# Two images of the dense expert network ahead of the edge columns, and edge values in a PSUM bank

## The chip, the core and the metric

The kernel runs on one core of a Trainium2 chip. The metric is the device time of one execution in microseconds, the median of several runs. Five engines work side by side: PE (TensorE, matrix products), DVE (VectorE), ACT (ScalarE), POOL (GpSimd) and SP (SyncE, which here issues DMAs); they meet only at semaphores.

## What is computed

The reference is a chain of six blocks on eight images of 32 x 32 tokens with 128 features: retention, a quantized convolution, a gated window sum, a routed expert network, window attention, and a graph attention that gates a small dense expert network. The change lies in the last block, with edits in the block before it that only load data early. Cut to what matters (M = 8192 tokens in use, 524288 edges drawn over 32768 nodes, 4 heads, 4 experts):

```python
h = (x_flat @ W_gat).reshape(M, HEADS, NUM_EXPERTS)
a_src, a_dst = (h * att_src).sum(-1), (h * att_dst).sum(-1)
e = leaky_relu(a_src[src] + a_dst[dst], 0.2)
ee = exp(e - segment_max(e, dst)[dst])
alpha = ee / (segment_sum(ee, dst)[dst] + 1e-16)
agg = segment_sum(h[src] * alpha[:, :, None], dst) + b_gat
scores = layernorm(agg).reshape(M, HEADS, NUM_EXPERTS).mean(1)
topk_s, topk_i = top_k(scores, 2); w = softmax(topk_s)
for ei in range(NUM_EXPERTS):                     # dense: every token, every expert
    g = where(topk_i == ei, w, 0.0).sum(-1)
    out += g[..., None] * (gelu(x @ W1[ei] + b1[ei]) @ W2[ei] + b2[ei])
```

The scatter (segment sums over target nodes) doesn't need the experts, and the experts don't need the scatter until the gates are known.

## The kernel before

Each engine has a program written out by hand; the order on an engine is the order of the text, and waits on semaphores tie the engines together. The edges have been sorted per partition in an earlier stage, so that only the first columns (one edge per partition) hold edges that count; the number of these, `plain`, is a value of the data, and in this data 320 columns are worked.

**Edge columns.** A chunk is 16 columns, a turn two chunks. For a chunk, POOL's `fetch` (line 903) issues 32 gathers with indices on chip: per column one for the source's record (20 words) and one for the target's (4 words). They land in `srcrec` and `dstrec`, two slots, even and odd chunks. DVE's `prepare` (lines 2386 to 2393) splits the keys and makes two one-hot tables by comparison: `ohl` (16 columns x 128, line 2390) and `oha` (16 x 64, line 2392). `attend` (lines 2397 to 2403) makes the scores, ACT's `edge_weights` (line 1735) their exp, and `weigh` (lines 2406 to 2412) the 20 values of each edge in `vals`; at its end `index` writes the gather indices for the chunk two ahead, which lets POOL's next but one fetch go. Per column DVE's `spread_columns` (line 2418) multiplies `oha` with `vals` into one of four buffers `rh` of 1280 words, and PE's `edge_column` (line 1385) multiplies `ohl` with that buffer and adds it up in PSUM banks 0 to 2 (6 matmuls in the trace, as an f32 product is two). DVE waits for PE four columns back (semaphore `scattered`); PE waits for DVE's column (`spread`). In a chunk DVE does 12 columns, then `prepare` and `attend` for the next chunk, then the other 4, then `weigh` for the next.

**Experts.** Per image 32 products on PE, `expert_part` (lines 1361 to 1377): for each of 4 experts and 2 halves two products of the first layer (`m1`, line 1370, banks 4 and 5) and two of the second (`m2`, line 1376, banks 6 and 7). ACT makes the Gelu (line 1744) between them and adds the bias after them (line 1749); SP stores the result (line 740). In the kernel before PE does one edge column and one expert part in turn: turn b carries image b. Eight turns carry the eight images (`IMAGES`), the rest of the turns columns alone.

**Start of the stage.** SP stores the records of the last image, waits for them (`rec_out`, line 728), then loads `rlast`, `m1`, `m2` and `select12` (lines 729 to 731, semaphore `w4_in`) and two normalized images (line 734). DVE waits for all four of `w4_in` before its first index, PE before its first column. The whole edge stage has PSUM bank 3 as an accumulator for counts of leftover chunks, which this data doesn't use; `vals` (two slots) and the key parts `kflt` lie in SBUF.

**Image loop before it.** Window attention, image by image; POOL gathers 16 row blocks per image at line 888, while DVE (lines 2309, 2317) and PE (lines 1301, 1310) do projection and attention of the image before. Nothing of it is changed; rows of it are read for what they show of the engines.

## Time and profile before

| | |
|---|---|
| median of 3 runs | 4155.36 us (4153.04 to 4157.29) |
| the profiled execution | 4138.02 us, its span 4136.2 us |
| PE busy | 3004.3 us (73%) |
| DVE busy | 2733.4 us (66%) |
| ACT busy | 1725.7 us (42%) |
| POOL busy | 1652.6 us (40%) |
| TensorE's granted clock, mean | 0.834 of full speed |

The profile is one execution, recorded instruction by instruction. All durations below are from it. "Idle before" is the time in which an engine stood still just before an instruction, and behind the arrow stands what the trace gives as its end: another engine's instruction, a DMA, "issue" (nothing that the trace shows) or "remote" (a signal without a visible sender). A matmul's end is modelled. Windows are counted from the start of the span.

### The profile page before, as it was taken

The numbers are of one execution on the slowest core, as the hardware profiler recorded it, in microseconds if no ns is written. First come the engines' busy times: TensorE is split into PE (matmuls) and PEld (weight loads), VectorE is DVE, ScalarE is ACT, GpSimd is POOL, SyncE is SP. The second block draws the span as 40 slices with busy tenths as digits, with TensorE's granted clock in tenths as the row PEclk, the third lists the DMA queues.
The fourth block names the chain that finished last, engine by engine and source line by source line (L and its number), as shares of the span: only waits on it lengthen the run. The fifth ranks groups of instructions, "written<-read, shape, count | busy, mean of one in ns | idle before, by whom it ended". The sixth has DMA issues, their size and how long they took to land.

```text
span 4136.2 us, 50285 instructions
## 1 busy us (share of the span) xinstructions
PE 3004.3 (73%) x13840; PEld 1460.9 (35%) x13840; DVE 2733.4 (66%) x3869; ACT 1725.7 (42%) x3342; POOL 1652.6 (40%) x1280
## 2 busy tenths in 40 slices
PE   0798998888984663776226677665289999999728
PEld 0222222222221232665114444443145555555302
DVE  2677877877864787999955555554156666667557
ACT  0587877787883562554114434333022222221000
POOL 0211211111100355999331111111758888888810
PEclk9999999999996765999655666666699999999858
DMA  6543244235401122766200000101011111111015
GB/s 227 148 123 93 82 128 128 50 109 143 123 11 61 57 75 89 234 212 206 84 26 27 26 26 26 37 26 32 7 26 32 29 32 32 29 27 14 4 52 193
DMA packets 247328, 319.15 MB, mean 77 GB/s; under 512 B 52300, under 2 KB 183436, under 8 KB 246680
## 3 DMA queue, kind: packets, MB, share of 16 engines
q1 hardware_dynamic: 217496, 296.77, 23.6%
q0 software_dynamic: 29696, 20.97, 3.4%
q14 instruction: 99, 0.81, 0.1%
q8 instruction: 37, 0.61, 0.1%
HBM read 170.95 MB, written 146.67 MB: 77 GB/s over the span
## 4 chain that ended last, share of the span: by engine, by line
POOL 23%; PE 16%; issue 15%; DVE 9%; ACT 2%; another core or an unknown queue 2%; DMA 2%; SPq 0%; DVEq 0%; POOLq 0%; ACTq 0%
POOL arena L903 17%; POOL arena L871 5%; PE banks L1263 3%; PE banks L1325 2%; PE banks L1276 1%; DVE arena L2317 1%; DVE mx L2319 1%; POOL sorted_dram L858 1%; DVE arena L2269 1%; DVE arena L2040 1%; DVE arena L2326 1%; PE banks L1310 1%; PE banks L1231 1%; PE banks L1335 1%
## 5 line engine op out<-in xcount | busy, mean ns | idle before, releaser
L1385 PE MATMUL banks<-arena 128*128 128x512 f32 (+1 forms) x1920 | 744.3, 529 | 111.0 <-DVE arena L2418 72.0
L2418 DVE TENSOR_TENSOR arena<-arena 128x1280 f32<-128x1280 f32 x320 | 471.5, 1490 | 346.3 <-PE banks L1385 262.7
L1385 PEld LDWEIGHTS banks<-arena 128*128 128x128 f32 x1920 | 370.3, 193 | 554.6 <-issue 476.3
L903 POOL DMA_INDIRECT arena<-dst_dram,edges_now x336 | 411.8, 1226 | 102.4 <-issue 102.4
L903 POOL DMA_INDIRECT arena<-src_dram,edges_now x336 | 407.9, 1214 | 99.5 <-issue 98.0
L1976 DVE TENSOR_TENSOR keys<-banks,arena 128x512 f32<-128x512 f32 x512 | 317.5, 681 | 111.2 <-PE banks L956 70.2
L1976 DVE TENSOR_TENSOR arena<-banks,arena 128x512 f32<-128x512 f32 x512 | 317.8, 681 | 88.2 <-PE banks L956 66.1
L1557 ACT ACTIVATE arena<-arena 128x512 f32<-128x512 f32 x512 | 285.6, 618 | 147.6 <-PE banks L979 77.5
L871 POOL TENSOR_TENSOR arena<-arena 128x256 f32<-128x256 f32 x144 | 338.8, 2387 | 20.4 <-ACT arena L1690 20.2
L2221 DVE TENSOR_TENSOR keys<-keys 128x2048 f32<-128x2048 f32 x132 | 340.1, 2616 | 2.3
L956 PE MATMUL banks<-arena 96*128 96x512 bf16 x1024 | 287.9, 395 | 49.7 <-DVE arena L1976 40.2
L1557 ACT ACTIVATE keys<-keys 128x512 f32<-128x512 f32 x512 | 279.2, 616 | 84.8 <-PE banks L979 83.6
L780 POOL TENSOR_TENSOR pool_spare<-pool_spare 128x1 f32<-128x1 f32 x54 | 22.3, 412 | 638.1 <-DVE work L2298 406.0
L802 POOL TENSOR_TENSOR work<-work,keys 128x512 f32<-128x512 f32 x32 | 41.0, 1282 | 549.8 <-ACT keys L1493 549.8
L956 PEld LDWEIGHTS banks<-arena 96*128 96x128 bf16 x1024 | 81.1, 98 | 354.9 <-DVE arena L1976 145.8
L1744 ACT ACTIVATE arena<-banks,mb 128x512 f32<-128x512 f32 x128 | 87.9, 687 | 275.3 <-PE banks L1370 195.6
L1749 ACT ACTIVATE keys<-banks,mb 128x512 f32<-128x512 f32 x64 | 44.0, 688 | 378.1 <-PE banks L1376 265.3
L792 POOL TENSOR_TENSOR keys<-keys 128x512 f32<-128x512 f32 x32 | 40.7, 1272 | 356.9 <-DVE keys L1883 356.9
L1583 ACT ACTIVATE work<-work 128x512 f32<-128x512 f32 x32 | 20.2, 630 | 371.2 <-DVE work L2014 367.9
L1239 PE MATMUL banks<-arena 128*128 128x128 f32 x584 | 104.2, 302 | 95.3 <-POOL arena L871 95.3
L1376 PE MATMUL banks<-arena 128*128 128x512 f32 x256 | 132.8, 601 | 50.8 <-ACT arena L1744 50.8
L1231 PE MATMUL banks<-arena 128*128 128x128 f32 x1152 | 156.3, 279 | 3.3 <-issue 2.1
(390 smaller groups left out, 5725.2 us busy)
## 6 DMA issues: line engine op xcount, KB each, us to landing
sorted_dram<-zeros SPq DMA_DIRECT2D x8, 8192.0 KB, 27.1
arena<-in_w SPq DMA_DIRECT2D x150, 384.0 KB, 4.1
arena<-parts_dram SPq DMA_DIRECT2D x192, 128.0 KB, 4.9
experts_dram<-keys SPq DMA_DIRECT2D x64, 256.0 KB
keys<-experts_dram SPq DMA_DIRECT2D x8, 2048.0 KB, 8.5
parts_dram<-nodes SPq DMA_DIRECT2D x16, 768.0 KB, 3.3
slot_out_dram<-arena SPq DMA_DIRECT2D x40, 256.0 KB, 4.4
arena<-sorted_dram SPq DMA_DIRECT2D x150, 64.0 KB, 3.4
```

The lines of the kernel that those rows point to most:

```text
L871: pool.tensor_tensor(slot_hid[:, j % RING], slot_silu[:, j % RING], slot_up[:, j % RING], ALU.mult)\
L903: pool.indirect_dma_start(to[:, s, t, :], None, table[:, :], bass.IndirectOffsetOnAxis(edges_now[:, s, n, t:t + 1].bitcast(U32), 0)).then_ ...
L956: pe.matmul(banks[:, j, :], k_st[0:STACK, head, a * P:(a + 1) * P], q_st[0:STACK, head, halves(qh)], start=True, stop=True).then_inc(score ...
L1231: last = pe.matmul(banks[:, 2 + j % 2, n * P:(n + 1) * P], staged[:, j, n * P:(n + 1) * P], xgt[:, j % RING, :], start=True, stop=True)
L1239: last = pe.matmul(banks[:, 4 + j % 2, 0:C], slot_hid[:, j % RING, n * P:(n + 1) * P], staged[:, j, 2 * HIDDEN + n * C:2 * HIDDEN + (n + 1 ...
L1263: last = pe.matmul(banks[:, bank, 0:NB], count_low[:, r, :, t], count_high[:, r, :, t], start=start and t == 0, stop=stop and t == CHUNK - ...
L1376: pe.matmul(banks[:, 6 + i % 2, :], m2[:, e, c, :], mh[:, 2 * (i % 2) + c, :], start=(c == 0), stop=(c == CHUNKS - 1)).then_inc(m_out, 1)
L1385: last = pe.matmul(banks[:, bank, 0:part.shape[1]], ohl[:, s, t, :], part, start=False, stop=False, skip_group_check=True)
L1557: act.activation(a_slots[r % 2][:, j, :], p_slots[r % 2][:, j, :], ACT.Abs).then_inc(absolute, 1)
L1976: dve.tensor_tensor(p_slots[r % 2][:, j, :], banks[:, j, :], table[:, PER_GROUP * g + j, at:at + HALF], ALU.mult).then_inc(masked, 1)
L2221: dve.tensor_tensor(vo[:, t], vi[:, 0], vi[:, 1], ALU.max if t else ALU.min).then_inc(sort_step, 1)
L2418: dve.tensor_tensor(rh[:, t % RH], oha[:, s, t:t + 1, :].broadcast_to([P, VALS, NB]), vals[:, s, t, :].unsqueeze(2).broadcast_to([P, VALS, ...
```

## The change

`LEAD = 2`: the products of images 0 and 1 are written out ahead of the first edge column on PE, and ACT's part of them (with the exp for chunk 0 in the middle of image 1). The loop then runs three pairs of turns; turn t does its columns with the products of image t + 2. Turns 6 and 7 are written out with columns alone. `vals` becomes one slot, in bank 3 behind the 64 count columns, and the key parts lie behind it as `key_now`; bank 3 is zeroed once with a finished product and no longer takes part in the closing one. Since `vals` has one slot, DVE waits for its own last spread of a chunk before it weighs the next. `m1` and `m2` are loaded ahead of the image loop; the first two normalized images are loaded as soon as they are stored, ahead of the wait for the records; `w4_in` counts two loads, not four. PE waits for the copy of the bound (`bound_step` 5), as that copy reads bank 7.

```diff
@@ -71,6 +71,7 @@
 REST = -(-(COLS // CHUNK - COUNTED) // TURNS)
 assert TURNS * TURNS * CHUNK == COLS and TURNS // AHEAD == IMAGES
 FFN_AT = CHUNK - 4
+LEAD = 2
 LAST_SRC = NODES - 1
 KEY_BASE = 0x20000000
 CLASS_BIT = 26
@@ -458,7 +459,7 @@
         G = carve([("m1", EXPERTS2 * HIDDEN), ("m2", EXPERTS2 * CHUNKS * C), ("mh", 4 * HALF), ("select", GE * P // 2),
                    ("rh", RH * VALS * NB), ("srcrec", AHEAD * CHUNK * VALS), ("dstrec", AHEAD * CHUNK * GH),
                    ("ohl", AHEAD * CHUNK * P), ("oha", AHEAD * CHUNK * NB), ("ez", 4 * CHUNK * GH),
-                   ("vals", AHEAD * CHUNK * VALS), ("rlast", VALS),
+                   ("rlast", VALS),
                    ("gsc", 8 * NB * GE), ("gst", 4 * NB), ("gates", (NB + 2 * BLOCKS) * GE),
                    ("dispT", L), ("gates8", 3 * BLOCKS * PARTS * GE), ("scaled_pair", 2 * HALF)])
         m1 = G["m1"].rearrange("p (e n) -> p e n", e=EXPERTS2)
@@ -477,7 +478,8 @@
         oha = G["oha"].rearrange("p (s t n) -> p s t n", s=AHEAD, t=CHUNK)
         rh = G["rh"].rearrange("p (s f n) -> p s f n", s=RH, f=VALS)
         ez = G["ez"].rearrange("p (s t n) -> p s t n", s=4, t=CHUNK)
-        vals = G["vals"].rearrange("p (s t n) -> p s t n", s=AHEAD, t=CHUNK)
+        vals = banks[:, 3, NB:NB + CHUNK * VALS].rearrange("p (t n) -> p t n", t=CHUNK)
+        key_now = banks[:, 3, NB + CHUNK * VALS:NB + CHUNK * (VALS + 2)].rearrange("p (s t) -> p s t", s=2)
         na = G["oha"][:, 0:6 * NB * GH].rearrange("p (s b h) -> p s b h", s=6, h=GH)
         nb = G["ohl"].rearrange("p (s b f) -> p s b f", s=4, f=GF)
         rlast = G["rlast"]
@@ -719,19 +721,23 @@
                 sp.dma_start(dst_dram[bass.ds(b * L, L), :].rearrange("(k p) n -> p k n", p=P),
                              now[:, :, VALS:VALS + GH]).then_inc(rec_out, 16)
 
+            for dst, name in ((m1, "m1"), (m2, "m2")):
+                sp.dma_start(dst, t_in[name]).then_inc(w2_in, 16)
             sp.dma_start(x_next, image(last_dram, 0)).then_inc(x2_in, 16)
             with sp.Fori(0, IMAGES - 1) as b:
                 sp.wait_ge(ln_src, b * 2 + (IMAGES + 1))
                 sp.dma_start(x_next, image(last_dram, b + 1)).then_inc(x2_in, 16)
                 store_last(b)
             store_last(IMAGES - 1)
+            def load_norm(b, s):
+                sp.dma_start(xn_pair[s], image(norm_dram, b)).then_inc(x3_in[s], 16)
+
+            sp.wait_ge(turn2_out, 32 * IMAGES + 32)
+            for s in range(2):
+                load_norm(s, s)
             sp.wait_ge(rec_out, 32 * IMAGES)
             sp.dma_start(rlast, src_dram[LAST_SRC:LAST_SRC + 1, :].broadcast_to([P, VALS])).then_inc(w4_in, 16)
-            for dst, name in ((m1, "m1"), (m2, "m2"), (select_in, "select12")):
-                sp.dma_start(dst, t_in[name]).then_inc(w4_in, 16)
-
-            def load_norm(b, s):
-                sp.dma_start(xn_pair[s], image(norm_dram, b)).then_inc(x3_in[s], 16)
+            sp.dma_start(select_in, t_in["select12"]).then_inc(w4_in, 16)
 
             def store_experts(b):
                 for i in range(STEPS2):
@@ -740,9 +746,6 @@
                     sp.dma_start(experts_dram[bass.ds(b, 1), e, :, halves(h)].rearrange("a p n -> p (a n)"),
                                  expert_out[:, i, :]).then_inc(expert_stored, 16)
 
-            sp.wait_ge(turn2_out, 32 * IMAGES + 32)
-            for s in range(2):
-                load_norm(s, s)
             with sp.Fori(0, IMAGES // 2 - 1) as pair:
                 for s in range(2):
                     store_experts(pair * 2 + s)
@@ -1350,15 +1353,15 @@
             pe.matmul(banks[:, 7, 256:256 + GH], ones[0:GH, :], diag4, start=True, stop=True).then_inc(bound_step, 1)
 
             pe.wait_ge(zero_ready, 2)
-            for n in range(4):
+            pe.matmul(banks[:, 3, 0:NB], zeros16[:, 0:P], zeros16[:, 0:NB], start=True, stop=True, skip_group_check=True)
+            for n in range(3):
                 last = pe.matmul(banks[:, n, :], zeros16[:, 0:P], zeros16[:], start=True, stop=False,
                                  skip_group_check=True)
-                if n == 2:
-                    last.then_inc(scattered, RH)
+            last.then_inc(scattered, RH)
             pe.wait_ge(cnt_step, 3)
             plain, valid = (pe.value_load(counts_int[0:1, n:n + 1], min_val=0, max_val=COLS) for n in range(2))
 
-            def expert_part(n, b, s):
+            def expert_part(n, b, s, pair):
 
                 i, part = divmod(n, 2 * CHUNKS)
                 h, e = divmod(i, EXPERTS2)
@@ -1386,12 +1389,19 @@
                                      stop=False, skip_group_check=True)
                 last.then_inc(scattered, 1)
 
-            pe.wait_ge(w4_in, 16 * 4)
-            with pe.Fori(0, IMAGES // 2) as pair:
+            pe.wait_ge(w2_in, 16 * (LOOP2_DMAS + 2))
+            pe.wait_ge(bound_step, 5)
+            for b in range(LEAD):
+                for n in range(AHEAD * CHUNK):
+                    expert_part(n, b, b, 0)
+            with pe.Fori(0, (IMAGES - LEAD) // 2) as pair:
                 for s in range(2):
                     for n in range(AHEAD * CHUNK):
                         edge_column(n, pair * 2 + s)
-                        expert_part(n, pair * 2 + s, s)
+                        expert_part(n, pair * 2 + (s + LEAD), s, pair + 1)
+            for turn in range(IMAGES - LEAD, IMAGES):
+                for n in range(AHEAD * CHUNK):
+                    edge_column(n, turn)
             with pe.Fori(0, TURNS - 1) as outer:
                 with pe.If((outer + 1) * (TURNS * CHUNK) < plain):
                     with pe.Fori(0, TURNS // AHEAD) as inner:
@@ -1404,8 +1414,8 @@
                     with pe.Fori(0, TURNS) as inner:
                         c = outer * TURNS + inner
                         with pe.If((COUNTED + c) * CHUNK < valid):
-                            count_chunk(COUNT_GROUP - 1, COUNTED + c, 3, False, False)
-            for n in range(4):
+                            count_chunk(COUNT_GROUP - 1, COUNTED + c, 3, False, True)
+            for n in range(3):
                 last = pe.matmul(banks[:, n, :], zeros16[:, 0:P], zeros16[:], start=False, stop=True,
                                  skip_group_check=True)
             last.then_inc(acc_done, 1)
@@ -1734,8 +1744,7 @@
                 act.wait_ge(edge_step, c * 2 + 1)
                 act.activation(ez[:, 2], ez[:, 0], ACT.Exp).then_inc(edge_step, 1)
 
-            edge_weights(0)
-            with act.Fori(0, IMAGES) as b:
+            def experts(b, weights):
                 for i in range(STEPS2):
                     e = i % EXPERTS2
                     for c in range(CHUNKS):
@@ -1748,10 +1757,15 @@
                         act.wait_ge(expert_stored, b * (16 * STEPS2) + 16)
                     act.activation(expert_out[:, i, :], banks[:, 6 + i % 2, :], ACT.Identity, bias=mb2[:, e:e + 1])\
                         .then_inc(expert_ready, 1)
-                    if i == 2:
-                        edge_weights(b * AHEAD + 1)
-                    if i == 6:
-                        edge_weights(b * AHEAD + 2)
+                    if i in weights:
+                        edge_weights(weights[i])
+
+            for b in range(LEAD):
+                experts(b, {4: 0} if b else {})
+            with act.Fori(0, IMAGES - LEAD) as turn:
+                experts(turn + LEAD, {2: turn * AHEAD + 1, 6: turn * AHEAD + 2})
+            for c in range((IMAGES - LEAD) * AHEAD, IMAGES * AHEAD):
+                edge_weights(c + 1)
             with act.Fori(0, TURNS - 1) as outer:
                 with act.If((outer + 1) * (TURNS * CHUNK) < plain):
                     with act.Fori(0, TURNS // AHEAD) as inner:
@@ -2369,8 +2383,9 @@
             go(dve.tensor_reduce(bound4, banks[0:GH, 7, 0:P], AX.X, ALU.max))
             dve.tensor_scalar(diag4, ident[0:GH, 0:GH], bound4, None, ALU.mult).then_inc(bound_step, 1)
             dve.wait_ge(bound_step, 4)
-            go(dve.tensor_copy(bound[:, 1, :], banks[:, 7, 256:256 + GH]))
-            dve.wait_ge(w4_in, 16 * 4)
+            dve.tensor_copy(bound[:, 1, :], banks[:, 7, 256:256 + GH]).then_inc(bound_step, 1)
+            dve.wait_ge(bound_step, 5)
+            dve.wait_ge(w4_in, 16 * 2)
 
             def leaky(out, z):
                 return dve.scalar_tensor_tensor(out, z, 0.2, z, ALU.mult, ALU.max)
@@ -2386,11 +2401,11 @@
             def prepare(c, s, go):
 
                 go(split_keys(kint, bass.ds(c * CHUNK, CHUNK), go))
-                go(dve.tensor_copy(kflt, kint))
+                go(dve.tensor_copy(key_now, kint))
                 go(dve.tensor_tensor(ohl[:, s], iota128.unsqueeze(1).broadcast_to([P, CHUNK, P]),
-                                     kflt[:, 0].unsqueeze(2).broadcast_to([P, CHUNK, P]), ALU.is_equal))
+                                     key_now[:, 0].unsqueeze(2).broadcast_to([P, CHUNK, P]), ALU.is_equal))
                 go(dve.tensor_tensor(oha[:, s], iota64.unsqueeze(1).broadcast_to([P, CHUNK, NB]),
-                                     kflt[:, 1].unsqueeze(2).broadcast_to([P, CHUNK, NB]), ALU.is_equal))
+                                     key_now[:, 1].unsqueeze(2).broadcast_to([P, CHUNK, NB]), ALU.is_equal))
 
             def attend(c, s, landed, go):
 
@@ -2405,8 +2420,8 @@
             def weigh(c, s, go):
 
                 dve.wait_ge(edge_step, c * 2 + 2)
-                go(dve.tensor_copy(vals[:, s, :, GF:VALS], ez[:, 2]))
-                dve.tensor_tensor(vals[:, s, :, 0:GF].rearrange("p t (h e) -> p t h e", h=GH),
+                go(dve.tensor_copy(vals[:, :, GF:VALS], ez[:, 2]))
+                dve.tensor_tensor(vals[:, :, 0:GF].rearrange("p t (h e) -> p t h e", h=GH),
                                   srcrec[:, s, :, 0:GF].rearrange("p t (h e) -> p t h e", h=GH),
                                   ez[:, 2].unsqueeze(3).broadcast_to([P, CHUNK, GH, GE]), ALU.mult).then_inc(vals_made, 1)
                 dve.wait_ge(vals_made, c + 1)
@@ -2416,7 +2431,7 @@
                 for t in columns:
                     dve.wait_ge(scattered, c * CHUNK + (t + 1))
                     dve.tensor_tensor(rh[:, t % RH], oha[:, s, t:t + 1, :].broadcast_to([P, VALS, NB]),
-                                      vals[:, s, t, :].unsqueeze(2).broadcast_to([P, VALS, NB]), ALU.mult).then_inc(spread, 1)
+                                      vals[:, t, :].unsqueeze(2).broadcast_to([P, VALS, NB]), ALU.mult).then_inc(spread, 1)
 
             def edge_turn(turn):
                 go = Chain(dve, vecC, turn, VECC)
@@ -2426,11 +2441,13 @@
                     prepare(c + 1, after, go)
                     attend(c + 1, after, turn * (32 * CHUNK) + 32 * CHUNK * (s + 1), go)
                     spread_columns(c, s, range(FFN_AT, CHUNK))
+                    dve.wait_ge(spread, turn * (AHEAD * CHUNK) + (s + 1) * CHUNK)
                     weigh(c + 1, after, go)
                 go.close()
 
             for c in range(AHEAD):
                 index(c, c, once)
+            dve.wait_ge(scattered, RH)
             prepare(0, 0, once)
             attend(0, 0, 32 * CHUNK, once)
             weigh(0, 0, once)
```

## Rows read from the trace of the kernel before

**Rows 1.** Edge stage by stretch: start:end length, PE PEld DVE ACT POOL, PEclk, DMA, GB/s
```profile
2870.00:3015.00 145.00, 30.99 (x61) 14.00 (x60) 20.15 (x29) 4.46 (x7) 96.24 (x99) 0.59 0.12 21
3015.00:3764.70 749.70, 749.70 (x1992) 378.73 (x1991) 468.01 (x475) 182.49 (x242) 588.78 (x484) 1.00 0.15 30
3764.70:3958.80 194.10, 146.26 (x385) 75.70 (x383) 111.98 (x117) 5.56 (x8) 146.17 (x110) 0.87 0.09 5
3958.80:4136.20 177.40, 97.80 (x237) 32.49 (x236) 119.86 (x236) 13.61 (x22) 0.00 (x0) 0.70 0.38 142
```

**Rows 2.** Timeline of PE, turn 7: start us, us, engine, line, operation
```profile
3734.66 2.31 PE L1385 MATMUL banks<-arena 128*128 128x512 f32 x6
...
3737.67 2.31 PE L1385 MATMUL banks<-arena 128*128 128x512 f32 x6
```

**Rows 3.** Groups of DVE by line: busy us, mean ns, idle before
```profile
L2418 DVE TENSOR_TENSOR arena<-arena 128x1280 f32<-128x1280 f32 x312 | 459.8, 1490 | 297.6 <-PE banks L1385 262.7 <-remote 27.9 <-issue 7.0
...
L2568 DVE TENSOR_TENSOR arena<-keys,banks 128x512 f32<-128x512 f32 x64 | 41.6, 679 | 20.6 <-PE banks L1432 16.0 <-DMA keys<-experts_dram 4.6
...
L2577 DVE TENSOR_TENSOR arena<-arena 128x512 f32<-128x512 f32 x32 | 22.1, 692 | 1.1
```

**Rows 4.** Timelines of POOL and DVE in turn 4, side by side
```profile
3401.12 1.45 POOL L903 DMA_INDIRECT arena<-dst_dram,edges_now  x1 [0.30 <-issue]
3400.26 1.49 DVE L2418 TENSOR_TENSOR arena<-arena 128x1280 f32<-128x1280 f32 x1 [1.51 <-PE banks L1385]
...
3405.88 2.54 POOL L903 DMA_INDIRECT arena<-src_dram,edges_now  x1 [0.30 <-issue]
3405.31 2.29 DVE L2390 TENSOR_TENSOR arena<-arena 128x2048 f32<-128x2048 f32 x1
```

**Rows 5.** Timeline of POOL, the starts of fetches 18 and 19
```profile
3787.27 0.48 POOL L780 TENSOR_TENSOR pool_spare<-pool_spare 128x1 f32<-128x1 f32 x1
...
3838.79 0.21 POOL L780 TENSOR_TENSOR pool_spare<-pool_spare 128x1 f32<-128x1 f32 x1
```

**Rows 6.** Timeline of PE, 16 columns without products
```profile
3791.30 34.64 PE L1385 MATMUL banks<-arena 128*128 128x512 f32 x96 [0.63 <-issue]
```

**Rows 7.** Timelines of POOL, PE and DVE, image loop, one projection
```profile
2241.88 0.95 POOL L888 DMA_INDIRECT arena<-slot_out_dram,arena  x1 [0.30 <-issue]
...
2249.39 0.94 POOL L888 DMA_INDIRECT arena<-slot_out_dram,arena  x1 [0.30 <-issue]
2247.91 1.95 PE L1301 MATMUL banks<-wqkv,arena 128*128 128x128 f32 x16
2249.07 0.69 DVE L2309 TENSOR_TENSOR arena<-banks,bv 128x512 f32<-128x512 f32 x1 [6.27 <-PE banks L1301]
2251.72 0.69 DVE L2309 TENSOR_TENSOR arena<-banks,bv 128x512 f32<-128x512 f32 x1 [1.96 <-remote]
```

**Rows 8.** Timeline of DVE, the same place in images 0, 5 and 7
```profile
2159.88 0.69 DVE L2309 TENSOR_TENSOR arena<-banks,bv 128x512 f32<-128x512 f32 x1 [2.14 <-remote]
...
2619.89 0.69 DVE L2309 TENSOR_TENSOR arena<-banks,bv 128x512 f32<-128x512 f32 x1 [1.72 <-remote]
...
2804.61 1.51 DVE L2309 TENSOR_TENSOR arena<-banks,bv 128x512 f32<-128x512 f32 x2 [7.18 <-PE banks L1301]
```

**Rows 9.** Timelines of DVE, PE and POOL at the start of the edge stage
```profile
2940.53 1.49 DVE L2418 TENSOR_TENSOR arena<-arena 128x1280 f32<-128x1280 f32 x1 [7.70 <-remote]
2961.53 1.49 DVE L2418 TENSOR_TENSOR arena<-arena 128x1280 f32<-128x1280 f32 x1 [19.51 <-issue]
2983.93 1.49 DVE L2418 TENSOR_TENSOR arena<-arena 128x1280 f32<-128x1280 f32 x1 [20.91 <-issue]
...
3012.67 2.08 PE L1376 MATMUL banks<-arena 128*128 128x512 f32 x2 [45.53 <-ACT arena L1744]
...
3004.07 0.95 POOL L903 DMA_INDIRECT arena<-dst_dram,edges_now  x1 [0.31 <-issue]
```

**Rows 10.** Timeline of DVE, the first index of the edge stage
```profile
2879.11 0.17 DVE L2382 TENSOR_SCALAR edges_now<-keys 128x16 int32<-128x16 int32 x1 [9.03 <-DMA arena<-in_select]
```

## The prediction

> **What bounds the kernel now.** I read the busy time by stretch first, then the groups by line inside the edge stage, then the engines' timelines. The edge stage is everything after 2870 us and falls into four stretches [rows 1]: 145.0 us at its start in which PE works 31.0; 749.7 us (turns 0 to 7, each edge column followed by one expert product) in which PE never rests; 194.1 us (turns 8 and 9, columns alone) with PE at 146.3; and 177.4 us after the last column, which the change does not touch. Up to 2870 us only the issue of two weight loads moves.
>
> In the second stretch PE runs 1992 matmuls, eight to a column with its product, so 249 pairs in 749.7 us: 3.01 us each [rows 1], which is also the distance of two columns in the timeline [rows 2], and 48.2 us for a chunk of 16. Without products 16 columns take 34.64, 2.165 each [rows 6]; a product is thus 0.85 on PE. PE bounds the stretch, but POOL is nearly as full: 588.8 us of work and 484 pauses of 0.30 are 734 of 749.7 [rows 1, 4]. In the third stretch POOL bounds: from one fetch of 32 gathers to the next are 51.5 us [rows 5] against PE's 34.6.
>
> Why POOL is that slow: a gather takes 0.94 us, and with its pause 1.25 [rows 7]; a fetch would be 32 x 1.25 = 40, 40.4 with the hand-over. Beside a DVE instruction that reads two SBUF operands it takes 1.45, beside the one-hot comparison 2.54 [rows 4]: it ends 0.82 us after that DVE instruction.
>
> **The change part by part.**
>
> PSUM operands. The spread (1.49 us [rows 3], 320 columns) and the two comparisons of a chunk take their second operand from bank 3. Their own price stays: 679 ns with one PSUM operand against 692 without, for 512 elements [rows 3], so 0 to -13 ns each, at most -5 us in all, and DVE is hidden behind PE. I take 0. What changes is POOL. The row to read is the bias addition from a bank at 2249.07: the gather that starts at 2249.39, inside it, still takes 0.94 [rows 7]. So I take it that the 32 gathers of a fetch run back to back at 1.25. Bounds for a fetch: 40.4 (no stall) and 51.5 (all stalls stay). The Trainium skill (SBUF — State Buffer, section "SBUF: two separate sides") says the same: the shared port pair is held by a DVE instruction with two SBUF inputs against a GpSimd instruction that reads SBUF. By that rule alone the result is rival A.
>
> Lead of two images. 2 x 32 products x 0.85 = 54 us leave turns 0 to 7 (now only 0 to 5 carry products, those of the image two ahead) and go in front of the first column. They lie in the idle 114 us of the first stretch; with that cover gone they cost 54 on the path. Four turns instead of two now run without products.
>
> Loads. m1 and m2 go ahead of the image loop; the two normalized images go ahead of the wait for the records, and the last small loads queue behind them on SP as they did behind m1 and m2. DVE stood 9.03 us on the old order [rows 10]: 0 to 9 gained, I take 3, as the bytes in front are the same but leave earlier (POOL's first fetch at 2877). The first x load, which m1 and m2 pass on SP's queue, could be late by as much; I take 0, since that stage's first gathers and the sorting before them lie over it. PE now waits for m1, m2 and the bound copy; behind that wait stand only the products, and DVE's first columns need PE's zero matmul, which is done before it. ACT, busy 182.5 of 749.7 [rows 1], keeps up with the lead.
>
> Smaller edits. weigh now waits for DVE's own last spread (bank 3 holds one chunk, not two): 0 to 1.5 us (one spread) x 20 chunks, I take 0.1 each; behind it on DVE stands the next chunk's first column, but where PE or POOL bounds it is off the path. One zero matmul less: 0. ACT does exp number 0 inside the lead, after 13 of 16 experts: DVE's first weigh stands behind that, and with it the third fetch.
>
> **What comes in its place.** PE's signals arrive late while gathers run unbroken. DVE gets PE's first half of a projection at once, at 2249.07; the second half is done on PE at 2249.86, but DVE starts on it only at 2251.72, while POOL is in a run of gathers that began at 2241.88 [rows 7]. Such a gap, 1.56 to 3.57 us, stands in all seven images that have gathers at that place (five marked "remote", first and last of these in [rows 8]); the eighth has no gathers, and both halves run through in 1.51 [rows 8]. Seven gathers at 1.25, about 9 us, go by before it. The large case is the first stretch: with fetches 0 to 2 unbroken, DVE's columns start at 2940.53, 2961.53 and 2983.93, one in 22.4 us; PE stands 45.5 us until 3012.67; all flows once the last gather, of 3004.07, is out [rows 9]. In turns 0 to 7 the same gathers, spread to 1.25 and 1.75 in turn by the DVE stalls [rows 4], delay nothing. So the stalls that the change removes are the gaps that PE's signals use. My forecast: after the change every fetch is a run of 32, 9 us of it free and 31 starved. A box in the Trainium skill (VectorE: DVE Perf Modes, section "The TRN2 errata") warns that a high rate of semaphore increments from one engine can deadlock another; the rows show delay, and whether it is the same thing no run here shows.
>
> **The sum (starved).** The lead starts at 2877: 10 products in 9 us, some 7 by trickle until fetch 1 ends at 2958 (71 us, two or so in 22.4, one each for the two layers), the other 47 in 40 us, to 2999. Fetch 2 goes out at 2991, after the exp, so chunk 0 is starved from 3000 to 3032 and has about 4 columns by then: 12 x 3.01 more, end 3068. Chunks 1 to 11: a fetch starts with each chunk; 3 columns in the free 9 us, 3 to 4 in the starved 31, then 9 x 3.01 = 27, and 2 for PE's clock after the rest (granted 0.59 in the first stretch against 1.00 in the second [rows 1]): 40.4 + 27 + 2 = 69.4 each, 763, to 3831. Chunks 12 to 18: one hand-off to a column and four buffers, so 11 columns by the fetch's end, 5 x 2.165 = 11, and 2: 53.4 each, 374, to 4205. Chunk 19 has no fetch beside it: 37, to 4242. Before, the last column ended at 3958.8 [rows 1]: +283. The profiled run of 4138.0 becomes 4421. The median of the runs stands 17.3 above that profiled run; I carry it along: 4155.4 + 283 = **4438**. Ends: two columns fewer in a starved stretch, 79 and 60 a chunk, +441, 4597; signals that trickle as in the seven images, 2 to 4 us late, four columns left instead of nine, 53 and 44 a chunk, +37, 4193.
>
> **Rivals.**
> A, unlocked and not starved (faster). The lead ends at 2877 + 54 + 4 for the clock = 2935 under fetches 0 and 1; 12 x 48.2 = 578, to 3513; fetches 14 to 20 follow on each other, 7 x 40.4 = 283, to 3796; the last four columns, 4 x (1.49 + 2.165) = 15, to 3811: -148, **4007**. For it: PE's floor of 320 x 2.165 + 256 x 0.85 = 911 us fits. Against: the seven images of rows 8, and rows 9. It decides where 32 gathers at 1.25 leave PE's signals alone.
> B, starved in the lead only, because attend and weigh still read SBUF twice and break the later runs: A with its columns from 2999, 64 later: -84, **4071**. Against: these instructions are short beside the comparison that makes the 2.54.
> C, the PSUM operand does not unlock POOL: lead as in the forecast, then 2999 + 12 x 48.2 + 8 x 51.5 = 3989, +31, **4186**. For it: rows 7 have an addition of 512, not a broadcast operand of 1280.
>
> **How the numbers follow.** Forecast 0.56, A 0.25, B 0.10, C 0.09. 0.2% is what a measurement of this kernel can tell from no change. Faster: A and B, 0.35. Within 0.2%: 0.02, the low edge of the forecast. Slower: the rest, 0.63. The likeliest case alone has 4193 to 4597; so that no more than 2 in 10 is left out, the range goes down to A: 4000 to 4600.
>
> **What would show it.** Gathers of the edge stage at a mean of 0.95 us show the unlocking; 1.2 and more show C. Spreads marked "remote" or "issue" with many us of idle before them, and PE below 0.8 busy in turns 0 to 5, are the forecast; PE never at rest there, with 40.4 per fetch, is A; a lead of 120 us with a clean stage behind it is B. The forecast falls if the late signals of rows 9 came from the first pass through the loops and not from unbroken gathers.

## The result, and the profile after

The changed kernel takes 4457.8 us (median of 10 runs, 4437.6 to 4472.0) against 4150.6 us for the kernel before beside it: 1.0744 times the time, 95% interval 1.0720 to 1.0767. The profiled execution took 4438.4 us, 300.4 more than that of before. The forecast was 4438, by PE's late signals.

The groups of the profile page, with busy time, mean ns of one instruction, idle time before it and what ended that:

```profile
L1388 PE MATMUL banks<-arena 128*128 128x512 f32 (+1 forms) x1920 | 790.4, 560 | 169.2 <-DVE arena L2433 130.7
L2433 DVE TENSOR_TENSOR arena<-arena,banks 128x1280 f32<-128x1280 f32 x320 | 465.2, 1484 | 648.1 <-remote 406.2
...
L783 POOL TENSOR_TENSOR pool_spare<-pool_spare 128x1 f32<-128x1 f32 x54 | 15.4, 286 | 1077.5 <-DVE edges_now L2398 637.4
L906 POOL DMA_INDIRECT arena<-src_dram,edges_now x336 | 317.4, 945 | 105.7 <-issue 105.7
L906 POOL DMA_INDIRECT arena<-dst_dram,edges_now x336 | 317.0, 943 | 102.4 <-issue 102.4
...
L1758 ACT ACTIVATE keys<-banks,mb 128x512 f32<-128x512 f32 x64 | 44.0, 687 | 536.0 <-remote 327.3
```

All 672 gathers of the edge stage now take 0.94 us, as in the image loop [rows 7] and no longer 1.45 to 2.54 [rows 4]. POOL became faster and then waited: 637.4 us for DVE's next index. DVE's spread kept its 1.48 us [rows 3], but stood idle 648.1 us before it instead of 297.6, of these 406.2 for a signal without a visible sender. ACT waits for the same kind of signal (327.3). PE's own waiting (169.2 us before its columns, most of it for DVE) follows from DVE's.

The same stage by stretch, cut at the boundaries of this run (columns as in [rows 1]): the lead, chunk 0, chunks 1 to 11, chunks 12 to 19, the tail.

```profile
2881.90:3004.50 122.60, 71.44 (x126) 25.85 (x125) 11.43 (x16) 34.62 (x50) 67.99 (x74) 0.74 0.16 40
3004.50:3063.70 59.20, 44.02 (x109) 21.21 (x108) 24.14 (x27) 10.16 (x14) 23.30 (x27) 0.88 0.13 30
3063.70:3815.00 751.30, 572.27 (x1409) 278.73 (x1408) 321.76 (x331) 119.32 (x165) 334.41 (x364) 0.87 0.10 21
3815.00:4264.40 449.40, 325.39 (x789) 161.67 (x787) 233.15 (x240) 4.71 (x11) 212.58 (x230) 0.84 0.07 4
4264.40:4436.60 172.20, 89.87 (x235) 29.91 (x235) 119.45 (x236) 13.61 (x22) 0.00 (x0) 0.73 0.39 146
```

Eleven chunks with products take 751.3 us, 68.3 each, where they took 48.2 [rows 1]; PE works 0.76 of the stretch, POOL 334 us of it. One of these chunks, by the timelines of POOL, DVE and PE:

```profile
3132.07 0.96 POOL L906 DMA_INDIRECT arena<-src_dram,edges_now  x1 [0.48 <-issue]
...
3170.79 0.94 POOL L906 DMA_INDIRECT arena<-dst_dram,edges_now  x1 [0.30 <-issue]
3199.84 0.19 POOL L783 TENSOR_TENSOR pool_spare<-pool_spare 128x1 f32<-128x1 f32 x1 [28.10 <-DVE edges_now L2398]
...
3141.89 1.49 DVE L2433 TENSOR_TENSOR arena<-arena,banks 128x1280 f32<-128x1280 f32 x1 [1.52 <-PE banks L1388]
3148.96 1.49 DVE L2433 TENSOR_TENSOR arena<-arena,banks 128x1280 f32<-128x1280 f32 x1 [5.59 <-PE banks L1388]
3163.69 1.49 DVE L2433 TENSOR_TENSOR arena<-arena,banks 128x1280 f32<-128x1280 f32 x1 [13.24 <-remote]
3177.00 5.68 DVE L2433 TENSOR_TENSOR arena<-arena,banks 128x1280 f32<-128x1280 f32 x4 [11.83 <-remote]
...
3145.55 2.31 PE L1388 MATMUL banks<-arena 128*128 128x512 f32 x6
...
3148.56 2.31 PE L1388 MATMUL banks<-arena 128*128 128x512 f32 x6
```

PE finishes two columns at 3147.86 and 3150.87; DVE, which needs just these buffers, starts at 3163.69 and 3177.00. At 3177.00 four spreads run on end: all that was held back comes at once; such a release is called a burst below. That is 44.9 us after the fetch's first gather, and 5.3 us after the end of its last (3171.73); so the hold outlasts POOL's work. It is so beside every fetch of this run from the third to the last but one, at 44.9 to 45.3 us. A signal here is the semaphore event at an instruction's end; the trace records most of them, not all. Of those recorded in the edge stage (2882 to 4228 us), 183 of PE's 486 come over 0.25 us after the instruction that sends them (called late from here on), and none of DVE's 511, ACT's 168 or POOL's 19. In the kernel before 12 of PE's 522 are late, eight of them at the start of the stage.

### The profile page after: what moved, and what is told of

It is laid out like the page before. It is cut to its first block, busy times and chain, and to the rows that moved or that the text cites. A ratio compares the mean times of both kernels' runs of the same rounds, so it can differ in the third digit from the quotient of the medians.

```text
span 4436.6 us, 50144 instructions
## 1 busy us (share of the span) xinstructions
PE 3093.7 (70%) x13839; PEld 1484.1 (33%) x13839; DVE 2723.9 (61%) x3869; ACT 1703.7 (38%) x3327; POOL 1455.4 (33%) x1280
## 4 chain that ended last, share of the span: by engine, by line
PE 26%; another core or an unknown queue 15%; issue 11%; DVE 11%; POOL 5%; ACT 2%; DMA 1%; SPq 1%; DVEq 0%; POOLq 0%; ACTq 0%
PE banks L1388 9%; POOL arena L874 5%; PE banks L1266 3%; PE banks L1379 2%; PE banks L1328 2%; PE banks L1373 2%; DVE arena L2054 1%; PE banks L1279 1%; DVE arena L2331 1%; DVE mx L2333 1%; DVE arena L2283 1%; DVE arena L2340 1%; PE banks L1313 1%; PE banks L1234 1%
## 5 line engine op out<-in xcount | busy, mean ns | idle before, releaser
L1388 PE MATMUL banks<-arena 128*128 128x512 f32 (+1 forms) x1920 | 790.4, 560 | 169.2 <-DVE arena L2433 130.7
L2433 DVE TENSOR_TENSOR arena<-arena,banks 128x1280 f32<-128x1280 f32 x320 | 465.2, 1484 | 648.1 <-remote 406.2
L1388 PEld LDWEIGHTS banks<-arena 128*128 128x128 f32 x1920 | 388.0, 204 | 630.3 <-issue 473.1
L783 POOL TENSOR_TENSOR pool_spare<-pool_spare 128x1 f32<-128x1 f32 x54 | 15.4, 286 | 1077.5 <-DVE edges_now L2398 637.4
L906 POOL DMA_INDIRECT arena<-src_dram,edges_now x336 | 317.4, 945 | 105.7 <-issue 105.7
L906 POOL DMA_INDIRECT arena<-dst_dram,edges_now x336 | 317.0, 943 | 102.4 <-issue 102.4
L1379 PE MATMUL banks<-arena 128*128 128x512 f32 x256 | 151.5, 685 | 200.2 <-ACT arena L1753 183.2
L1758 ACT ACTIVATE keys<-banks,mb 128x512 f32<-128x512 f32 x64 | 44.0, 687 | 536.0 <-remote 327.3
L1242 PE MATMUL banks<-arena 128*128 128x128 f32 x584 | 104.3, 302 | 94.7 <-POOL arena L874 94.7
L982 PE MATMUL banks<-keys,ones 128*32 128x512 f32 x1024 | 143.3, 630 | 23.2 <-ACT keys L1567 23.2
```

The lines of the kernel that those rows point to most:

```text
L906: pool.indirect_dma_start(to[:, s, t, :], None, table[:, :], bass.IndirectOffsetOnAxis(edges_now[:, s, n, t:t + 1].bitcast(U32), 0)).then_ ...
L982: last = pe.matmul(banks[ROWS * j:ROWS * (j + 1), 5, :], ones[:, 0:ROWS], a_slots[r % 2][:, j, :], start=(a == 0), stop=(a == BLOCKS - 1))
L1242: last = pe.matmul(banks[:, 4 + j % 2, 0:C], slot_hid[:, j % RING, n * P:(n + 1) * P], staged[:, j, 2 * HIDDEN + n * C:2 * HIDDEN + (n + 1 ...
L1379: pe.matmul(banks[:, 6 + i % 2, :], m2[:, e, c, :], mh[:, 2 * (i % 2) + c, :], start=(c == 0), stop=(c == CHUNKS - 1)).then_inc(m_out, 1)
L1388: last = pe.matmul(banks[:, bank, 0:part.shape[1]], ohl[:, s, t, :], part, start=False, stop=False, skip_group_check=True)
L2433: dve.tensor_tensor(rh[:, t % RH], oha[:, s, t:t + 1, :].broadcast_to([P, VALS, NB]), vals[:, t, :].unsqueeze(2).broadcast_to([P, VALS, NB ...
```

## Experiments

Ratios are to the kernel before, run beside each. Diffs are against the changed kernel and show the lines that matter. "Span" is that of the profiled execution.

**The two halves apart.** Theory: unbroken gathers hold back PE's signals. Rivals: the lead and its order cost the time, or DVE's reads of bank 3 get in the way of PE's accumulation.

`lead_sbuf`:

```diff
+                   ("vals", CHUNK * VALS), ("rlast", VALS),
-        vals = banks[:, 3, NB:NB + CHUNK * VALS].rearrange("p (t n) -> p t n", t=CHUNK)
+        vals = G["vals"].rearrange("p (t n) -> p t n", t=CHUNK)
-        key_now = banks[:, 3, NB + CHUNK * VALS:NB + CHUNK * (VALS + 2)].rearrange("p (s t) -> p s t", s=2)
+        key_now = kflt
```

> The changed kernel with edge values and key parts back in SBUF (one slot of values; the lead, the early loads and the wait for DVE's own spread stay). Theory (PE's signals arrive late while gathers run unbroken, and the PSUM operands took away the stalls that broke the runs): gathers beside spreads again at 1.45 us, beside the comparison 2.5, mean above 1.1 over the stage; the lead stays starved under fetches 0 and 1 and ends near 3004 us as in the changed kernel; then 12 chunks of 48.2 and 8 of about 50: profiled run near 4170, 0.94 of the changed kernel's. Rival 1 (the order of lead and turns itself makes chunks of 68 us): stays near 4438. Rival 2 (late signals everywhere come from the first pass through the code): lead late, stage clean, as the theory; told apart by the next kernel.

Measured: 1.0038 of before (1.0022 to 1.0055), span 4163.5. POOL's groups and DVE's spread over the stage:

```profile
L2433 DVE TENSOR_TENSOR arena<-arena 128x1280 f32<-128x1280 f32 x320 | 470.9, 1491 | 247.5 <-PE banks L1388 237.2 <-issue 8.2 <-remote 2.0
L906 POOL DMA_INDIRECT arena<-dst_dram,edges_now x336 | 417.0, 1241 | 102.4 <-issue 102.4
L906 POOL DMA_INDIRECT arena<-src_dram,edges_now x336 | 415.7, 1237 | 99.5 <-issue 98.3
```

The stalls are back (1.24 us a gather) and the remote waits are gone (2.0 us for 406.2). The lead alone doesn't make the chunks of 68 us; under fetches 0 and 1 it stays starved, POOL's third fetch starts 114 us after its first gather (84 in the kernel before), and it seems that this costs more than the lead saves: from first gather to last column it takes 1092.1 us against 1078.5.

`psum_nolead`:

```diff
-LEAD = 2
+LEAD = 0
-            for b in range(LEAD):
-                experts(b, {4: 0} if b else {})
+            edge_weights(0)
-                        expert_part(n, pair * 2 + (s + LEAD), s, pair + 1)
+                        expert_part(n, pair * 2 + (s + LEAD), s, pair + LEAD // 2)
```

> The changed kernel without the lead (no image ahead of the columns, turns 0 to 7 carry the products of images 0 to 7 as in the kernel before); PSUM operands and early loads stay. Theory (unbroken gathers starve PE's signals): fetches 40 us long, gathers at 0.94, chunks of about 68 us in 16 chunks with products and 58 to 60 in the three after, first column chunk near 3012: last column near 3012 + 16 x 68.3 + 3 x 59 + 37 = 4319, profiled run near 4495, slower than the changed kernel by 1.3%. Rival (the lead or its order costs the time, PSUM operands are free): 4120 to 4150, the time of the kernel before.

Measured: 1.0760 (1.0738 to 1.0782), the changed kernel's time; span 4460.9. DVE's spread waits as in the changed kernel:

```profile
L2432 DVE TENSOR_TENSOR arena<-arena,banks 128x1280 f32<-128x1280 f32 x320 | 466.4, 1485 | 728.5 <-remote 434.6 <-PE banks L1388 196.2 <-issue 97.6
```

The forecast took 1.3% more than the changed kernel; what the lead is worth here can't be told from the noise (the two intervals overlap). With `lead_sbuf` this puts the loss on the PSUM operands, not on the lead.

**Is it the operand or the gathers?** Two kernels keep the operands and slow POOL. `pause_pair` puts a short addition after each pair of gathers:

```diff
+                        k, rest = divmod(2 * t + n + 1, 2)
+                        if rest == 0:
+                            pool.wait_ge(pool_step, c * 17 + (k + 2))
+                            pool.tensor_tensor(pause[:, 0:240], pool_spare[:, 4:5].broadcast_to([P, 240]),
+                                pool_spare[:, 4:5].broadcast_to([P, 240]), ALU.add).then_inc(pool_step, 1)
```

> The changed kernel with one short POOL addition of 128x240 after each pair of gathers (some 0.6 us, which sets the gathers at 1.25 and about 1.75 us in turn, as the DVE stalls set them in turns 0 to 7 of the kernel before). Theory (unbroken gathers): no late PE signals, lead over near 2940, fetch 48 to 49 us and chunk as long: 20 chunks end near 3900, profiled run near 4077, faster than the kernel before by 1.5%. Rival 1 (DVE's reads of bank 3 collide with PE's accumulation in PSUM and delay PE): POOL's pace changes nothing, chunks stay at 68 us, 4440. Rival 2 (POOL's total work sets the pace): a longer fetch makes it slower, 4500 or more.

Measured: 0.9859 (0.9834 to 0.9884), span 4072.2. POOL's timeline, then lead, chunks 0 to 11 and the rest by stretch:

```profile
3070.91 0.96 POOL L907 DMA_INDIRECT arena<-src_dram,edges_now  x1
3072.18 0.94 POOL L907 DMA_INDIRECT arena<-dst_dram,edges_now  x1 [0.30 <-issue]
3073.14 0.60 POOL L912 TENSOR_TENSOR arena<-pool_spare 128x240 f32<-128x240 f32 x1
3073.89 0.96 POOL L907 DMA_INDIRECT arena<-src_dram,edges_now  x1 [0.16 <-issue]
```

```profile
2878.60:2938.00 59.40, 56.53 (x122) 21.88 (x120) 11.50 (x16) 33.51 (x49) 49.79 (x61) 0.97 0.26 75
2938.00:3515.00 577.00, 574.14 (x1527) 289.50 (x1526) 353.70 (x358) 133.21 (x181) 483.81 (x588) 1.00 0.15 31
3515.00:3895.00 380.00, 294.31 (x765) 152.36 (x764) 235.74 (x235) 4.71 (x11) 313.08 (x381) 0.88 0.09 5
```

Slowing POOL by a fifth (a pair from 2.50 to 2.98 us) makes the kernel 8% faster than the changed one. The first column comes 62 us after the first gather (2940.3), PE works 574 of the next 577 us, and not one of its 449 signals is late, though DVE reads bank 3 as before. The rivals of bank 3 and of POOL's total work fall.

`follow` ties the gathers to the columns instead:

```diff
                 for t in range(CHUNK):
+                    if t > 2:
+                        if follow:
+                            pool.wait_ge(spread, (c - AHEAD) * CHUNK + (t - 2))
+                        take_wait(pool_step, 2, c * 14 + (t - 1))
```

> The changed kernel with POOL's gathers tied to the columns: from fetch 2 on, the pair t (t over 2) waits until DVE has done column t - 2 of the chunk that runs beside it, by a 128x1 addition on POOL that carries the wait. Theory (unbroken gathers): fetches 0 and 1 stay unbroken and the lead ends near 3004 as in the changed kernel; from there the gathers are two in 3.0 us and nothing is late: 12 chunks of 48.2, 7 of about 42 (POOL's own 1.25 a gather plus the hand-overs), one of 37: last column near 3914, profiled run near 4093, faster than the kernel before by 1.1%. Rival (reads of bank 3 collide with PE): chunks of 68 us stay, 4440. Rival 2 (a wait on DVE's count delays POOL so that fetches end late): DVE waits for landings at its attend, 4150 to 4300.

Measured: 1.0188 (1.0165 to 1.0211), span 4210.1, a miss. POOL and DVE in one fetch, which begins at 3267.28:

```profile
3287.75 0.95 POOL L910 DMA_INDIRECT arena<-src_dram,edges_now  x1 [0.15 <-issue]
3289.01 0.94 POOL L910 DMA_INDIRECT arena<-dst_dram,edges_now  x1 [0.30 <-issue]
3294.37 0.19 POOL L783 TENSOR_TENSOR pool_spare<-pool_spare 128x1 f32<-128x1 f32 x1 [4.42 <-DVE arena L2439]
...
3284.93 1.49 DVE L2439 TENSOR_TENSOR arena<-arena,banks 128x1280 f32<-128x1280 f32 x1 [6.39 <-remote]
3292.72 8.49 DVE L2439 TENSOR_TENSOR arena<-arena,banks 128x1280 f32<-128x1280 f32 x6 [6.30 <-PE banks L1394]
```

DVE runs four columns ahead of PE, so the waits let 18 gathers through at 1.28 us each before POOL stands. The burst comes at 3292.72, 25.4 us after the first gather: 18 gathers by 1.41. It is not a gap that frees the signals, it seems, but a time per gather.

**Run or rate?** `pause_8` and `pause_16` put one longer addition (128x560, 128x1100) after 8 or 16 gathers, `pause_pair_short` one of 128x130 after each pair; only the run length and the width in the diff of `pause_pair` change, with the count of its wait. Theory U says that an unbroken run of gathers holds the signals, theory R that their mean rate does.

> The changed kernel with one POOL addition of 128x560 (some 1.4 us, about 1.2 more than the plain pause) after each eighth gather; mean distance of the gathers about 1.41 us, in the middle of the two that are known (1.29 in follow: late signals; 1.47 in pause_pair: none). Theory U (what counts is an unbroken run; about seven gathers are free and a gap of a microsecond empties what waits): no late signals, a fetch each 45.4 us, lead over near 2940, 12 chunks of 48.2 and 7 of 45.4: last column near 3874, profiled run near 4053. Theory R (what counts is the mean rate, a backlog that grows where gathers come closer than some 1.4 us): the same if that distance is below 1.41, else partly late, 4100 to 4300. Rival (POOL must pause after each pair): chunks of 60 and more, 4250.

> The changed kernel with one POOL addition of 128x1100 (some 2.75 us) after each sixteenth gather: the mean distance is that of pause_8 (1.42 us), but the runs are twice as long. Theory U (unbroken runs): in each run of 20 us some 9 are free and 11 starved, so two stalls in each chunk, chunks of about 58 us: profiled run near 4250. Theory R (mean rate): the time of pause_8, near 4053.

> The changed kernel with a POOL addition of 128x130 (some 0.33 us, of which about 0.17 are added to the plain pause) after each pair of gathers: mean distance 1.33 us, runs of two. Theory U (unbroken runs, any gap after each pair is enough): no late signals, a fetch each 43.1 us, last column near 3854, profiled run near 4033. Theory R (mean rate): 1.33 is nearer to the 1.29 of follow, which had late signals, than to 1.47, which had none: chunks of 52 to 60 us, 4150 to 4300.

Measured: `pause_8` 1.0406 (1.0330 to 1.0482), `pause_16` 1.0635 (1.0555 to 1.0716), `pause_pair_short` 1.0245 (1.0170 to 1.0320). U's times fail in all three (4053, 4250 and 4033 against medians of 4304, 4399 and 4236); R holds for `pause_pair_short` and, by its branch for a limit above the distance, for `pause_8`, but its 4053 for `pause_16` fails. The additions came out shorter than I took them (1.13 and 2.03 us), so a run and its pause take 11.01 us for 8 gathers and 21.88 for 16; for `pause_pair_short` 2.79 for 2. In all three the burst comes 45 to 47 us after a fetch's first gather, whether its gathers last 41.6 us (`pause_16`), 42.7 (`pause_8`) or 44.1 (`pause_pair_short`), and in the changed kernel at 45 for 39.7. That gave theory S: 45.0/32 = 1.405 us a gather, and a pause that is too short to let the run be worked off leaves the rest to the next: 8 gathers want 11.24 us, 16 want 22.48, 2 want 2.81. `pause_16_long` puts it to the test with long runs at a lower rate:

```diff
-                            pool.tensor_tensor(pause[:, 0:1100], ...
+                            pool.tensor_tensor(pause[:, 0:1754], ...
```

> pause_16 with its addition after each sixteenth gather lengthened from 128x1100 to 128x1754 (2.03 to some 3.2 us): runs of 16 gathers at 1.25 us as before, mean distance 1.44 instead of 1.37. Theory S (1.405 us a gather): behind a run of 16 some 16 x 0.155 = 2.5 us wait, and the gap clears them, so signals up to 2.5 us late, which four buffers cover for the most part: chunks near 48 to 50 us, span near 4035 to 4080. Theory U (a run of more than 8 unbroken gathers starves whatever the mean): two stalls in each chunk, 4300 or more as in pause_16.

Measured: 0.9914 (0.9877 to 0.9951), span 4104.5. POOL and DVE in one fetch:

```profile
3287.99 0.96 POOL L907 DMA_INDIRECT arena<-src_dram,edges_now  x1 [0.48 <-issue]
3307.68 3.13 POOL L912 TENSOR_TENSOR arena<-pool_spare 128x1754 f32<-128x1754 f32 x1
3310.97 0.96 POOL L907 DMA_INDIRECT arena<-src_dram,edges_now  x1 [0.16 <-issue]
...
3304.85 1.49 DVE L2438 TENSOR_TENSOR arena<-arena,banks 128x1280 f32<-128x1280 f32 x1 [6.11 <-remote]
3310.49 7.08 DVE L2438 TENSOR_TENSOR arena<-arena,banks 128x1280 f32<-128x1280 f32 x5 [4.16 <-PE banks L1393]
...
3333.49 2.88 DVE L2438 TENSOR_TENSOR arena<-arena,banks 128x1280 f32<-128x1280 f32 x2 [7.63 <-PE banks L1393]
```

The same runs of 16, now with 22.98 us to the next, and 291.6 us of span less. The bursts come 22.5 us after each run's first gather (3287.99 to 3310.49, 3310.97 to 3333.49), 16 by 1.41, as S has it. But signals are late inside a run by up to 8.1 us, where S had expected 2.5, the time by which the gathers are behind: S tells when a hold ends, not how long a signal waits in it. Four buffers cover such delays only in part; hence 4104 and not the 4035 to 4080 expected.

**How near to 1.40?** `pause_pair_160` is `pause_pair` with 128x160, and `pause_pair_160_nolead` the same with the diff of `psum_nolead`; `pause_8_nolead` is `pause_8` with that diff.

> pause_pair with the addition cut from 128x240 to 128x160 (0.46 us by the line through the four sizes run so far): a pair in 2.84 us, mean distance 1.42. Theory S (each gather occupies for 1.405 us something through which PE's signals must go; estimate from the moment at which the held signals come in a burst, 45.0 to 46.1 us after a fetch's first gather whatever its length, so 45.0/32): 1.42 is above 1.405, no late signals, a fetch each 45.8 us; POOL bounds the end: fetch 19 over at 2881 + 20 x 45.8 = 3797, last column 56 us later as in pause_pair, span near 4030, 1.0% below pause_pair. Rival (the limit lies between 1.42 and the 1.47 of pause_pair): partly late, 4150 or more.

> pause_pair_160 without the lead (turns 0 to 7 carry the products of images 0 to 7). Theory: with no late signals POOL's 45.8 us a fetch set the end and PE's work is the same 911 us in both: first column near 2934, 16 chunks of 48.2 to 3705, then 34.6 each until fetch 19 (3797) bounds: last column near 3847, within 10 us of pause_pair_160. Rival (the lead is worth the 54 us that it moves): 50 us slower.

> pause_8 without the lead (turns 0 to 7 carry the products of images 0 to 7). Once no signal is late, POOL sets the pace in both: 21 fetches of 45.4 us. Theory (the lead brings little, as POOL and not PE is then the bound): first column near 2930, 16 chunks of 48.2, 3 of 45.4, one of 37: last column near 3874 as with the lead, the two within 10 us. Rival (the lead is worth the 54 us of products that it moves): 50 us slower than pause_8.

Measured: 0.9829 (0.9797 to 0.9862), span 4051.9; 0.9846 (0.9815 to 0.9878), span 4064.6; and 1.0394 (1.0316 to 1.0473) beside `pause_8`'s 1.0406. DVE's spread over the stage in `pause_pair_160` and, below, in `pause_pair`:

```profile
L2438 DVE TENSOR_TENSOR arena<-arena,banks 128x1280 f32<-128x1280 f32 x316 | 464.3, 1485 | 287.8 <-PE banks L1393 186.4 <-remote 68.6 <-issue 32.6
```

```profile
L2438 DVE TENSOR_TENSOR arena<-arena,banks 128x1280 f32<-128x1280 f32 x320 | 468.1, 1485 | 230.0 <-PE banks L1393 198.5 <-issue 31.4
```

At 1.42 the expected "none late" is wrong: 179 signals of 431 are late again, above all where fetches follow each other without a rest (1 to 5, 15 to 19); but by 8.5 us at most, and these fetches still come at 45.8 us. So the distance at which nothing is late lies between 1.42 and 1.49 when PE sends at its full rate, above 1.405; why it is above, no run shows. The two kernels' intervals overlap; from first gather to last column the profiled ones take 996.5 us (`pause_pair_160`) and 1023.8 (`pause_pair`). Of all kernels here `pause_pair_160` has the lowest median, 1.7% below the kernel before. Without the lead that stretch is 1004.2: 8 us more, in one execution each, and the intervals overlap. In `pause_8` the medians lie the other way (4303.8 with the lead, 4294.8 without), within theirs; but the condition of that forecast, no late signal, isn't met there. So the 54 us that the rival gave to the lead are refuted, and its worth, if any, isn't told from the noise.

**Which operand?** `keys_psum` has the diff of `lead_sbuf` for `vals` only.

> The changed kernel with only the key parts in bank 3; the values are back in SBUF (one slot). Theory S: the spreads stall every second gather again (1.25 and 1.75 us in turn while columns run), the comparisons no longer stall it; a fetch of some 46 to 47 us, mean distance above 1.405, so no late signals beside columns; fetches 0 and 1 have no spreads beside them, so the lead stays late as in the changed kernel and fetch 2 starts near 2995; then 12 chunks of 48.2 and 6 fetches of some 48: fetch 19 over near 3861, last column near 3917, span near 4094, faster than the kernel before by 1%. Rival (the comparison's stalls are what kept the mean above 1.405): late signals, chunks of 52 us and more, 4200.

Measured: 0.9981 (0.9959 to 1.0004), no difference from before. POOL beside the spreads:

```profile
3149.76 1.45 POOL L906 DMA_INDIRECT arena<-dst_dram,edges_now  x1 [0.30 <-issue]
3151.51 0.95 POOL L906 DMA_INDIRECT arena<-src_dram,edges_now  x1 [0.30 <-issue]
3152.76 1.45 POOL L906 DMA_INDIRECT arena<-dst_dram,edges_now  x1 [0.30 <-issue]
```

The spread's stall of 0.50 in each pair is a pause for free: 3.00 us a pair, and from the third fetch on 8 late signals of 474, by 1.7 us at most. Under fetches 0 and 1, which have no spreads beside them, 14 are late. It is the values in PSUM that take the pause away. The last six fetches follow at 50.65 us on the mean (46.1 to 55.1), not at 48, and the expected 1% did not come; from first gather to last column it takes 1063.1 us against 1078.5 in the kernel before.

## Why the prediction was right, step by step

- **Unlocking.** Forecast: gathers at 0.95, 40.4 us a fetch. Measured: 0.94, and 40.0 from the first fetch to the second (2881.95 to 2921.97). Rival C falls for the changed kernel; `lead_sbuf` is what it describes, and it cost 17 us where C had 31.
- **Own price of the operands.** Forecast 0: 1484 ns against 1490 [rows 3].
- **What takes the stalls' place.** The forecast read it from [rows 7 to 9], and `pause_pair` against the changed kernel shows it: only the distance of the gathers differs. What was wrong is the form. "The gaps that PE's signals use" and "9 us free, 31 starved" make it a matter of unbroken runs; the runs show a rate. A fetch of 32 at 1.25 holds signals for 32 x 1.40 = 45 us, not 40.4, and the first 13 to 16 us are free, not 9. [rows 9] were read wrong here: not all flows once the last gather is out. The trace's semaphore events have the burst there at 3014.76 to 3014.87, 9.7 us and more after that gather's end; from the first of the 96 gathers (2880.30) that is 1.40 us each, in the kernel before. So it is in the lead of the changed kernel (last section).
- **Lead.** Forecast 2999 for its end and 2991 for fetch 2: 3004.5 and 2995.2. More products were free (18, not 10), and the hold lasted longer (to 2971.7, not 2958); the two misses cancelled.
- **Chunks 1 to 11.** Forecast 69.4 each, 763: 68.3, 751.3. Seven columns before the burst as forecast, but in the chunk above five on time and two held, not three and three to four; then 44.9 + 23.4 in place of 40.4 + 27 + 2. A hold longer by 4.5 and a rest shorter by 5.6 cancel, so that the chunk comes out to 1 us is luck.
- **Chunks 12 to 19.** Forecast 374 + 37 = 411: 449.4. This is the term that was mis-sized, by 38: with the hold at 45 instead of 40.4, 4.6 us in each of seven chunks are 32 of it; nothing on the other side cancels them here.
- **Sum.** Last column forecast at 4242, +283: 4264.4, +305.6 against [rows 1]. The tail gave 5 back (172.2 for 177.4), hence 300.4 between the profiled executions; the medians, 4457.8 against the forecast 4438, are 20 apart.
- **Loads.** Forecast 3 us of DVE's 9.03 [rows 10]; its wait is now 6.71, so 2.3. It doesn't show in the time: over the runs here the first gather comes anywhere from 2878.7 to 2901.0, by what lies before it.
- **Rivals A and B.** B fell: attend and weigh break nothing, the runs of 32 last 39.65 us in every chunk. A's mechanism (PE at its floor) is what `pause_pair` comes near, but its 40.4 a fetch cannot be had with the signals on time: at 45.8, with some still late, the time is 4060, not 4007.
- The stated way to fall, late signals in the first pass only, is refuted by every later chunk.

## What to carry to other kernels

A stall of an engine that is not the bottleneck may be what paces a shared path: before taking it away, look where the engine already runs without it (here the image loop and the start of the stage) and whose signals are late there. If a faster engine makes others wait for signals that were sent long ago, put the pace back and measure at which rate the waits vanish; a short filler instruction on that engine was worth 8% of the changed kernel's time here, which is 1.4 to 1.7% below the kernel before. And work out the bound that remains, POOL's gathers here, before paying for a reordering like the lead, which then moved no more than the noise.

## What the runs showed of the hardware

PE's semaphore signals behave as if each indirect gather that POOL issues occupied something that they have to pass, for about 1.40 us, while POOL issues one in 1.25; they go freely again when that is worked off. POOL's first gather and the last of fetches 0 and 1 in the lead of the changed kernel, and beside them DVE's wait for fetch 0 and ACT's waits for PE's signals:

```profile
2881.95 0.96 POOL L906 DMA_INDIRECT arena<-src_dram,edges_now  x1 [0.47 <-issue]
...
2920.66 0.94 POOL L906 DMA_INDIRECT arena<-dst_dram,edges_now  x1 [0.30 <-issue]
...
2960.68 0.95 POOL L906 DMA_INDIRECT arena<-dst_dram,edges_now  x1 [0.30 <-issue]
...
2923.67 0.23 DVE L2414 TENSOR_TENSOR arena<-arena 128x64 f32<-128x64 f32 x1 [38.15 <-DMA arena<-dst_dram,edges_now]
...
2947.15 0.69 ACT L1753 ACTIVATE arena<-banks,mb 128x512 f32<-128x512 f32 x1 [4.23 <-remote]
2958.34 0.69 ACT L1758 ACTIVATE keys<-banks,mb 128x512 f32<-128x512 f32 x1 [10.50 <-remote]
2964.64 0.69 ACT L1753 ACTIVATE arena<-banks,mb 128x512 f32<-128x512 f32 x1 [5.61 <-remote]
2968.85 0.69 ACT L1753 ACTIVATE arena<-banks,mb 128x512 f32<-128x512 f32 x1 [3.52 <-remote]
2971.70 0.69 ACT L1758 ACTIVATE keys<-banks,mb 128x512 f32<-128x512 f32 x1 [2.16 <-PE banks L1379]
```

Waiting ends some 10 us after the last gather does: the last late event of PE comes at 2970.92, and ACT's start at 2971.70 is the first on time. 64 gathers from 2881.95 to there are at most 1.402 each, beside 1.40 for 96 (the kernel before), 1.404 for 32 (the chunk above) and 1.406 for 16 (`pause_16_long`). Until then a held signal gets through now and then: the starts above lie 11.19, 6.30 and 4.21 apart, multiples of 0.70, half of 1.40. It is PE's signals above all: in the edge stage of the changed kernel, `psum_nolead`, `pause_pair_160` and `keys_psum` none of the recorded events of DVE, ACT or POOL is late, and DVE's and ACT's are in no run here. But POOL's own can be. In `follow` the short addition in front of a pair of gathers waits for the one before it, and in the second fetch seven of these signals come 1.8 to 4.6 us late:

```profile
2971.93 0.19 POOL L783 TENSOR_TENSOR pool_spare<-pool_spare 128x1 f32<-128x1 f32 x1 [2.37 <-remote]
2974.75 0.19 POOL L783 TENSOR_TENSOR pool_spare<-pool_spare 128x1 f32<-128x1 f32 x1 [0.28 <-remote]
2977.57 0.19 POOL L783 TENSOR_TENSOR pool_spare<-pool_spare 128x1 f32<-128x1 f32 x1 [0.28 <-remote]
```

POOL, waiting for itself, then does a pair in 2.82 us, 1.41 a gather: the same time once more. The gathers' own data isn't held: DVE goes on at 2923.67, 2.07 us after the end of fetch 0's last gather, while PE's signals wait. What the shared thing is, and whether its 1.40 us goes with the rows of a gather, no run here shows.

The Trainium skill (SBUF — State Buffer, section "SBUF: two separate sides") says that a DVE instruction with two SBUF inputs locks a GpSimd instruction that reads SBUF out of the shared port pair; the trace agrees (1.45 and 2.54 us become 0.94 with one input from PSUM, and `keys_psum` has 1.45 back beside the spread alone).

The Trainium skill (VectorE: DVE Perf Modes, section "The TRN2 errata") warns that a high rate of semaphore increments from one engine can deadlock another, and advises to space dense increments. No run here shows a deadlock: what was held came, late. Spacing POOL's gathers is what helped here; whether it is the same thing stays open.
